# Segment sums of a Mamba mixer as two f32r matmuls over a high and a low part, and a normalisation spread over two chunks

## The chip, the cores and the metric

One NeuronCore of a Trainium2 chip runs the whole program. It has five engines that work side by side and wait for one another by semaphores: TensorE (PE: matmuls into PSUM, with PEld for its weight loads), VectorE (DVE), ScalarE (ACT), GpSimd (POOL) and SyncE (SP, which issues transfers). The metric is the device time of one run in microseconds, lower is better; a kernel's time is the median of its runs.

## The reference

Three layers on x of shape (8, 1024, 128), float32: half an expert layer, a mixer of the Mamba-2 kind, half an expert layer, each added to its input. The expert layers are alike and use the same weights. Cut to what matters here:

```python
def _L0_attn_ref(x, W_in, conv_w, conv_b, dt_bias, A_log, D, norm_w, W_out):
    zxbcdt = x @ W_in
    z, xBC = zxbcdt[..., :D_INNER], zxbcdt[..., D_INNER:D_INNER + CONV_DIM]
    dt = jax.nn.softplus(zxbcdt[..., -NHEADS:] + dt_bias)
    xBC = jax.nn.silu(_causal_depthwise_conv(xBC, conv_w, conv_b))
    ...
    A = -jnp.exp(A_log)
    decay = jnp.exp(dt * A)
    def step(h, inp):
        dec_t, dt_t, x_t, B_t, C_t = inp
        h = h * dec_t[:, :, None, None] + (dt_t[:, :, None] * x_t)[..., None] * B_t[:, None, None, :]
        y_t = jnp.einsum('bhpn,bn->bhp', h, C_t)
        return (h, y_t)
    ...
    y = ys + D[None, None, :, None] * xs
    y = _rms(y * jax.nn.silu(z)) * norm_w
    return _rms(y @ W_out) + x

x = x + 0.5 * _L0_ffn_ref(_layernorm(x), router_w, w_gate, w_up, w_down)
x = x + _L0_attn_ref(_layernorm(x), W_in, conv_w, conv_b, dt_bias, A_log, D, norm_w, W_out)
x = x + 0.5 * _L0_ffn_ref(_layernorm(x), router_w, w_gate, w_up, w_down)
```

The expert layer sends each token to the best two of eight experts.

## The kernel before

The 8192 tokens are 64 tiles of 128; a tile is also a chunk of the mixer, and 8 chunks (CT) are one sequence. The program has three blocks: the first expert layer, the mixer, the second expert layer. The change lies in the mixer alone.

The mixer doesn't scan token by token. For each chunk t and each of 4 heads it needs the decay between every pair of tokens, exp of the sum of da = dt * A between them. ACT makes `da_masked` (L1154, `mask`): for each head, the 128x128 matrix `upto` (ones on and above the diagonal) scaled by that chunk's da, one da per partition; 128x512 in all. PE multiplies `after` (ones below the diagonal) with it in one fp32 matmul (L1014, at the end of `front`), which sums da over each stretch of tokens into a PSUM bank, and ACT takes the exponential (`decay`, L1172). DVE's `mix` multiplies it with C B^T of the chunk, PE's `mid` applies the result and updates the state, and DVE's `after_mid` makes `y`, with `x_skip` (D * x) that POOL has made (L920).

What sets the order is the code itself: each engine has its own instruction stream, written out by hand as a loop over t. In the iteration of t, PE does `front(t+1)` (transposes of the chunk, C B^T, segment sums), then the first half of a conv group of the next sequence, `turn_y(t-1)`, the projection of z, the rest of the convs, `project(t-1)`, `mid(t)`; ACT does `front(t+1)` (copy to `tok`, exponential), `mask(t+2)`, `y_copy(t-1)`, conv and z copies, `out_copy(t-1)`; DVE does `mix(t+1)`, `after_mid(t)`, `residual(t+16+6)`. Into certain chunks of a sequence, by their number c in it, go larger pieces: on DVE `factors` (c = 1: the scales of three normalisations), `finish_rows` (c = 2) and `dt_end` (c = 5: softplus and da of the next sequence), on ACT the silus (c = 5). An engine that comes to a wait stands, and all that is written behind it too.

Routing for the second expert layer runs beside it, one sequence behind another: at fixed distances from a sequence's end, given by `STATS, MOMENTS, NORM, TURN, LOGITS, CHOOSE, COUNTS` (L886), its rows are normalised by ACT (L1241 to L1244, helper at L458), turned by PE (L467), copied to `r_xT` by ACT (L473) and multiplied with the router's weights. `since(t, q, STAGE)` is 0 in the chunk at which sequence q's stage falls due. NORM is 10, TURN 11 and 12: so ACT normalises the eight tiles of q in the iteration with c = 2, and PE turns four of them in each of the two that follow.

POOL makes `x_skip` for chunk t+1 in iteration t, and then issues indirect DMAs: in iterations 0 to 39 two gathers of expert outputs (L369), in 40 to 51 and 56 to 63 four scatters of routed rows (L594). `skip(t)` waits for the chunk's `tok` and for `y` of chunk t-2.

Split products in f32r (high and low part of a value in a reduced format, three or two matmuls instead of an fp32 one) are already used for the convs (L963) and the experts.

## Time and profile before

| | |
|---|---|
| median of 3 runs | 1287.68 us (1286.43 to 1287.95) |
| the profiled execution | 1287.0 us, span 1285.0 us |
| PE | busy 1051.6 us (82%) |
| DVE | busy 887.8 us (69%) |
| ACT | busy 766.0 us (60%) |
| POOL | busy 543.8 us (42%) |
| mixer | from about 415 to 977 us of the span; PE 483.4, DVE 410.4, ACT 403.0, POOL 203.1 us busy |
| segment sums L1014 | 64 matmuls in 128 records, 72.2 us |
| masks L1154 | 256 instructions, 81.1 us, mean 392 ns |

The busy time of an engine is its sum over the span. Matmul records overlap, since matmuls are pipelined: the time that one holds PE is the distance between starts, not the length of its record. A wait in square brackets at a row's end is the idle time of that engine just before the row, and what ended it.

### The profile page before, as it was taken

How to read it: one execution, taken by the hardware profiler on the slowest of the kernel's cores; microseconds unless marked ns; L12 is line 12 of the kernel's file. 1: busy time of each engine (PE TensorE's matmuls, PEld its weight loads, DVE VectorE, ACT ScalarE, POOL GpSimd, SP SyncE). 2: the span in 40 equal slices, each digit the busy share in tenths (PEclk: the TensorE clock that was granted, in tenths of full speed). 3: DMA queues.
4: the chain of work that ended last, by engine and by line, in shares of the span. 5: the costliest groups of instructions: out<-in, count | busy, mean ns of one | idle time of the engine just before them, and what ended most of it. 6: DMA issues, size and time to landing. Idle time of an engine off the chain costs nothing. (4 is left out here: it accounts for less than half of the span.)

```text
span 1285.0 us, 22928 instructions
## 1 busy us (share of the span) xinstructions
PE 1051.6 (82%) x6280; PEld 882.0 (69%) x6280; DVE 887.8 (69%) x2652; ACT 766.0 (60%) x1971; POOL 543.8 (42%) x595
## 2 busy tenths in 40 slices
PE   3487898759959989898989978897784999999950
PEld 3376787658847777776867766686563888888840
DVE  6556669538852577787686767667785776888862
ACT  5263675425536886877777774877463565555530
POOL 2660625745600323333223224562361076666665
PEclk9998999979969999999998988999787899999985
DMA  9666533334400000000000000010214244444453
GB/s 314 203 229 230 162 92 103 98 99 121 125 28 1 14 17 17 18 17 17 14 17 15 16 13 26 26 36 15 111 40 148 65 130 130 131 133 133 130 166 86
DMA packets 131591, 111.89 MB, mean 87 GB/s; under 512 B 15248, under 2 KB 116368, under 8 KB 131344
## 3 DMA queue, kind: packets, MB, share of 16 engines
q1 hardware_dynamic: 115088, 76.85, 19.4%
q0 software_dynamic: 16384, 33.59, 8.8%
q8 instruction: 58, 0.95, 0.3%
q14 instruction: 61, 0.50, 0.1%
HBM read 52.44 MB, written 57.93 MB: 86 GB/s over the span
## 5 line engine op out<-in xcount | busy, mean ns | idle before, releaser
L594 POOL DMA_INDIRECT x_dispatched<-xn_sb,row x256 | 252.1, 985 | 237.1 <-DVE row L558 118.1
L369 POOL DMA_INDIRECT f_y_in<-y_dispatched,row x176 | 166.6, 946 | 114.2 <-DVE x_sb L380 67.5
L920 POOL TENSOR_TENSOR x_skip<-tok,d_skip 128x256 f32<-128x256 f32 x64 | 41.1, 643 | 343.8 <-DVE y L1346 184.7
L963 PE MATMUL bank<-xT_high,wc_high 128*128 128x512 f32 x256 | 128.8, 503 | 3.7 <-DVE xT_low L1272 3.0
L709 PE MATMUL bank<-shared,f_hh 128*128 x312 | 86.5, 354 | 30.3 <-DVE f_yr L766 30.2
L963 PE MATMUL bank<-xT_low,wc_high 128*128 128x512 f32 x256 | 103.7, 405 | 0.0
L963 PE MATMUL bank<-xT_high,wc_low 128*128 128x512 f32 x256 | 103.5, 404 | 0.0
L743 DVE TENSOR_TENSOR f_hf<-f_sg,banks 128x512 f32<-128x512 f32 x80 | 53.9, 673 | 59.0 <-ACT f_sg L717 44.9
L717 ACT ACTIVATE e_sg<-banks 128x512 f32<-128x512 f32 x80 | 46.9, 586 | 79.9 <-PE banks L689 79.9
L717 ACT ACTIVATE f_sg<-banks 128x512 f32<-128x512 f32 x80 | 47.0, 587 | 77.3 <-PE banks L689 77.3
L369 POOL DMA_INDIRECT y_in<-y_dispatched,row x80 | 81.0, 1012 | 18.1 <-issue 13.0
L743 DVE TENSOR_TENSOR e_hf<-e_sg,banks 128x512 f32<-128x512 f32 x80 | 53.9, 674 | 45.1 <-ACT e_sg L717 41.2
L709 PE MATMUL bank<-shared,e_hh 128*128 x312 | 83.5, 344 | 1.3 <-DVE e_yr L766 1.1
L709 PEld LDWEIGHTS bank<-shared,f_hh 128*128 128x128 f32 x312 | 61.4, 197 | 32.8 <-issue 31.9
L1331 DVE TENSOR_TENSOR state<-state_decayed,bank 128x256 f32<-128x256 f32 x56 | 23.6, 421 | 86.4 <-PE bank L1032 85.7
L1154 ACT ACTIVATE da_masked<-upto,da 128x128 f32<-128x128 f32 x256 | 81.1, 392 | 0.0
L1030 PEld LDWEIGHTS bank<-x_dt,mix 128*128 128x128 f32 x512 | 71.8, 204 | 4.6 <-issue 1.0
L1014 PE MATMUL banks<-da_masked,after 128*128 128x512 f32 x128 | 72.2, 648 | 1.7 <-ACT da_masked L1154 1.7
L687 PE MATMUL banks<-shared,f_xh 128*128 x156 | 70.1, 449 | 3.2 <-DVE f_xl L758 2.4
L710 PE MATMUL bank<-shared,f_hl 128*128 x312 | 71.3, 228 | 0.0
L710 PE MATMUL bank<-shared,e_hl 128*128 x312 | 69.8, 224 | 0.0
L687 PE MATMUL banks<-shared,e_xh 128*128 x156 | 68.3, 438 | 1.8 <-issue 1.6
(281 smaller groups left out, 3283.6 us busy)
## 6 DMA issues: line engine op xcount, KB each, us to landing
f_xr<-x_dispatched SPq DMA_DIRECT2D x76, 128.0 KB, 2.3
y_dispatched<-f_yr SPq DMA_DIRECT2D x76, 128.0 KB
e_xr<-x_dispatched SPq DMA_DIRECT2D x76, 128.0 KB, 2.3
y_dispatched<-e_yr SPq DMA_DIRECT2D x76, 128.0 KB
w_split<-shared SPq DMA_DIRECT2D x8, 768.0 KB
shared<-w_split SPq DMA_DIRECT2D x8, 768.0 KB, 6.9
x_dispatched<-zeros SPq DMA_DIRECT2D x2, 2304.0 KB, 10.1
x_sb<-in_x_dram SPq DMA_DIRECT2D x8, 512.0 KB, 6.4
```

The source lines that it names most:

```text
L369: nc.gpsimd.indirect_dma_start(out=self.y_in[n % 4][k][:], out_offset=None, in_=yd_dram[self.home[t]], in_offset=bass.IndirectOffsetOnAxis ...
L594: nc.gpsimd.indirect_dma_start(out=xd_dram[g.home], in_=xn_sb[:, t, :], in_offset=None, out_offset=bass.IndirectOffsetOnAxis(ap=row[k][:, ...
L687: pe.matmul(to, high, w[:, 0:2 * H], start=True, stop=False)
L709: pe.matmul(to, self.hh[i % 2][:, 2 * u + c, :], w[:, at:at + 2 * D], start=(c == 0), stop=False)
L710: last = pe.matmul(to[:, 0:D], self.hl[i % 2][:, 2 * u + c, :], w[:, at:at + D], start=False, stop=(c == 1))
L717: nc.scalar.activation(self.sg[i % 2][:, 0:n, :], b_gu[i % 2][:].rearrange("p (u f) -> p u f", u=2)[:, 0:n, 0:H], ACT.Silu).then_inc(self. ...
L743: nc.vector.tensor_tensor(self.hf[i % 2][:, 0:n, :], self.sg[i % 2][:, 0:n, :], b_gu[i % 2][:].rearrange("p (u f) -> p u f", u=2)[:, 0:n, ...
L920: nc.gpsimd.tensor_tensor(xsd[t % 2][:], tok[t % 2][:, 0:INNER].rearrange("p (h d) -> p h d", d=HD), bc(d_skip[:].unsqueeze(2), [P, HEADS, ...
L963: last = pe.matmul(acc[:], wc[w][:, tap, k * P:(k + 1) * P], xTb[x][:, at:at + 512], start=(tap == 0 and i == 0), stop=(tap == CONV_K - 1 ...
L1014: pe.matmul(b_seg[:], after[:], dam[t % 2][:].rearrange("p h i -> p (h i)"), start=True, stop=True).then_inc(s_sg, 1)
L1030: pe.matmul(b_y[:, h * HD:(h + 1) * HD], mm[i][:, h, :], xdt[i][:, h, :], start=True, stop=True)
L1154: last = nc.scalar.activation(dam[t % 2][:, h, :], upto[:], ACT.Copy, scale=da[b % 2][:, c, h:h + 1])
```

## The change

- The fp32 matmul of the segment sums becomes two f32r matmuls into the same bank, with `after_rounded` (`after` copied once to f32r by DVE) as the stationary side: one over `da_masked`, made by ACT as before but from da's high part, and one over `da_masked_low`, from the low part, which is new.
- DVE splits da at the end of `dt_end`: `da_high` is da rounded to f32r, `da_low` the rest. ACT's mask waits for the split.
- POOL makes `da_masked_low`, one multiplication of 128x512 a chunk, ahead of `x_skip` of the same chunk. PE waits for it between the two matmuls.
- Routing's normalisation: four of the eight tiles at NORM, four one chunk later.

```diff
@@ mixer
-            dam = [tb(f"da_masked{i}", [P, HEADS, P]) for i in range(2)]
+            dam = [tb(f"da_masked{i}", [P, HEADS, P], f32r) for i in range(2)]
+            dam_low = [tb(f"da_masked_low{i}", [P, HEADS, P], f32r) for i in range(2)]
+            da_high = [tb(f"da_high{s}", [P, CT, HEADS], f32r) for s in range(2)]
+            da_low = [tb(f"da_low{s}", [P, CT, HEADS]) for s in range(2)]
+            after_r = tb("after_rounded", [P, P], f32r)
...
@@ gpsimd
+                    def mask_low(t):
+                        b, c = divmod(t, CT)
+                        pool.wait_ge(s_split, b + 1)
+                        if t >= 2:
+                            pool.wait_ge(s_sg, t - 1)
+                        nc.gpsimd.tensor_tensor(dam_low[t % 2][:], bc(da_low[b % 2][:, c, :].unsqueeze(2), [P, HEADS, P]),
+                                                bc(upto[:].unsqueeze(1), [P, HEADS, P]), ALU.mult).then_inc(s_dml, 1)
+
+                    mask_low(0)
                     skip(0)
                     for t in range(TILES):
                         if t + 1 < TILES:
+                            mask_low(t + 1)
                             skip(t + 1)
                         if SOON <= t + AHEAD + 2 < TILES:
                             combine.pool(pool, t + AHEAD + 2)
@@ tensor, front
                         pe.wait_ge(s_dm, t + 1)
-                        pe.matmul(b_seg[:], after[:], dam[t % 2][:].rearrange("p h i -> p (h i)"), start=True,
+                        pe.matmul(b_seg[:], after_r[:], dam[t % 2][:].rearrange("p h i -> p (h i)"), start=True, stop=False)
+                        pe.wait_ge(s_dml, t + 1)
+                        pe.matmul(b_seg[:], after_r[:], dam_low[t % 2][:].rearrange("p h i -> p (h i)"), start=False,
                                   stop=True).then_inc(s_sg, 1)
...
@@ scalar, mask
-                        act.wait_ge(s_da, b + 1)
+                        act.wait_ge(s_split, b + 1)
...
-                            last = nc.scalar.activation(dam[t % 2][:, h, :], upto[:], ACT.Copy, scale=da[b % 2][:, c, h:h + 1])
+                            last = nc.scalar.activation(dam[t % 2][:, h, :], upto[:], ACT.Copy,
+                                                        scale=da_high[b % 2][:, c, h:h + 1].bitcast(fp32))
...
@@ scalar, the loop
-                            if since(t, q, NORM) == 0:
+                            h = since(t, q, NORM)
+                            if h in (0, 1):
                                 act.wait_ge(s_fac, q + 3)
-                                for n in range(KS):
+                                for n in (2 * h, 2 * h + 1):
                                     r.normed(act, KS * q + n, CT * q, rstd3[:, 2 * CT:], shift2[:, CT:])
...
@@ vector, dt_end
                         dve.wait_ge(s_da, b + 1)
+                        ch(nc.vector.tensor_copy(da_high[b % 2][:], da[b % 2][:]))
+                        nc.vector.tensor_tensor(da_low[b % 2][:], da[b % 2][:], da_high[b % 2][:].bitcast(fp32), ALU.subtract
+                                                ).then_inc(s_split, 1)
...
@@ vector, ahead of the loop
+                    nc.vector.tensor_copy(after_r[:], after[:]).then_inc(s_ar, 1)
```

On POOL, in the iteration that holds the last scatters ahead of `x_skip` of chunk 49, it stands like this before (`x_skip0` is that of chunk 48, `row1` and `row2` are the two rows of each token):

```order
L920 TENSOR_TENSOR x_skip0<-tok0,d_skip 128x256
L594 DMA x_dispatched3<-xn_sb,row1 7040x128
L594 DMA x_dispatched3<-xn_sb,row2 7040x128
L594 DMA x_dispatched3<-xn_sb,row1 7040x128
L594 DMA x_dispatched3<-xn_sb,row2 7040x128
L920 TENSOR_TENSOR x_skip1<-tok1,d_skip 128x256
```

And so after the change:

```order
L927 TENSOR_TENSOR x_skip0<-tok0,d_skip 128x256
L594 DMA x_dispatched3<-xn_sb,row1 7040x128
L594 DMA x_dispatched3<-xn_sb,row2 7040x128
L594 DMA x_dispatched3<-xn_sb,row1 7040x128
L594 DMA x_dispatched3<-xn_sb,row2 7040x128
L935 TENSOR_TENSOR da_masked_low1<-da_low0,upto 128x512
L927 TENSOR_TENSOR x_skip1<-tok1,d_skip 128x256
```

The low mask of chunk 49 has come in behind the scatters that follow `x_skip` of chunk 48.

On ACT, from routing's normalisation (L458) in the iteration with c = 2 to the copy `yT` of the iteration after the next, before (L198 is the mixer's own normalisation, for the sequence after the next):

```order
L458 ACTIVATE xn_sb<-x_sb,factor_shift,factor_rstd 128x128 x8
L1165 ACTIVATE tok<-banks 128x384
L1172 ACTIVATE decay<-banks 128x512
...
L1133 ACTIVATE shared<-banks 128x260
L473 ACTIVATE r_xT<-banks 128x256 x2
L198 ACTIVATE xn_sb<-x_sb,factor_shift,factor_rstd 128x128 x4
L1165 ACTIVATE tok<-banks 128x384
L1172 ACTIVATE decay<-banks 128x512
L1154 ACTIVATE da_masked<-upto,da 128x128 x4
L1178 ACTIVATE yT<-bank 128x256
```

And after:

```order
L458 ACTIVATE xn_sb<-x_sb,factor_shift,factor_rstd 128x128 x4
L1186 ACTIVATE tok<-banks 128x384
L1193 ACTIVATE decay<-banks 128x512
...
L1153 ACTIVATE shared<-banks 128x260
L473 ACTIVATE r_xT<-banks 128x256 x2
L458 ACTIVATE xn_sb<-x_sb,factor_shift,factor_rstd 128x128 x4
L198 ACTIVATE xn_sb<-x_sb,factor_shift,factor_rstd 128x128 x4
L1186 ACTIVATE tok<-banks 128x384
L1193 ACTIVATE decay<-banks 128x512
L1174 ACTIVATE da_masked<-upto,da_high 128x128 x4
L1199 ACTIVATE yT<-bank 128x256
```

Four of the eight have moved behind `r_xT`, ahead of the four of L198.

## Rows read from the trace of the kernel before

**Rows 1.** Windows: stretch, length, then busy (count) by engine, PE's granted clock, DMA.

```profile
617.79:624.43 6.64, 6.64 (x39) 5.42 (x38) 5.51 (x17) 5.48 (x19) 2.54 (x3) 1.00 0.08 20
624.43:631.36 6.93, 6.93 (x43) 5.81 (x42) 6.06 (x18) 4.63 (x17) 2.55 (x3) 1.00 0.08 19
631.36:638.71 7.35, 7.35 (x45) 6.19 (x44) 4.17 (x12) 4.63 (x17) 2.73 (x3) 1.00 0.08 21
638.71:646.99 8.28, 7.61 (x45) 6.22 (x44) 7.44 (x41) 5.22 (x18) 2.55 (x3) 1.00 0.06 16
646.99:657.00 10.01, 8.37 (x49) 6.49 (x48) 9.59 (x27) 8.14 (x26) 2.63 (x3) 1.00 0.05 14
657.00:664.75 7.75, 7.33 (x43) 5.88 (x42) 5.75 (x18) 5.99 (x21) 2.75 (x3) 1.00 0.07 19
664.75:679.86 15.11, 10.13 (x64) 8.39 (x62) 11.62 (x36) 14.10 (x26) 4.14 (x5) 0.95 0.03 9
679.86:689.46 9.60, 9.60 (x43) 7.43 (x42) 2.71 (x7) 5.86 (x18) 0.95 (x1) 0.72 0.06 16
```

**Rows 2.** Timeline of PE: start, length, engine, line, operation, tiles, shapes.

```profile
560.01 1.02 PE L1014 MATMUL banks<-da_masked,after 128*128 128x512 f32 x2
...
561.11 0.40 PE L963 MATMUL bank<-xT_low,wc_high 128*128 128x512 f32 x1
561.35 0.40 PE L963 MATMUL bank<-xT_high,wc_low 128*128 128x512 f32 x1
```

**Rows 3.** Groups of POOL: busy us, mean ns, idle before.

```profile
L920 POOL TENSOR_TENSOR x_skip<-tok,d_skip 128x256 f32<-128x256 f32 x64 | 41.1, 643 | 343.8 <-DVE y L1346 184.7 <-ACT tok L1165 159.1
L321 POOL MEMSET zeros<- 128x512 f32 x1 | 0.5, 524 | 0.3 <-POOLq L1782 0.3
```

**Rows 4.** Timeline: DVE beside POOL's elementwise work, and one row without it.

```profile
659.97 0.42 DVE L1312 TENSOR_TENSOR x_dt<-tok,dt 128x256 f32<-128x256 f32 x1
...
666.47 0.61 POOL L920 TENSOR_TENSOR x_skip<-tok,d_skip 128x256 f32<-128x256 f32 x1 [4.66 <-ACT tok L1165]
666.50 0.29 DVE L1307 TENSOR_TENSOR g_masked<-banks,upto 128x128 f32<-128x128 f32 x1
...
666.70 0.66 DVE L1312 TENSOR_TENSOR x_dt<-tok,dt 128x256 f32<-128x256 f32 x1
```

**Rows 5.** Timeline of stretches 27 and 28: POOL, DVE and PE.

```profile
642.39 0.95 POOL L369 DMA_INDIRECT y_in<-y_dispatched,row  x1 [0.30 <-issue]
...
650.16 0.42 DVE L1346 TENSOR_TENSOR y<-y,shared 128x256 f32<-128x256 f32 x1
...
650.64 0.44 PE L1043 MATMUL bank<-ident,y 128*128 128x128 f32 x2 [1.22 <-DVE y L1346]
```

**Rows 6.** Timeline of stretches 27 to 29: ACT, and PE's projection.

```profile
646.44 3.19 ACT L458 ACTIVATE xn_sb<-x_sb,factor_shift,factor_rstd 128x128 f32<-128x128 f32 x8 [0.35 <-DVE factor_shift L1378]
...
656.51 1.64 ACT L198 ACTIVATE xn_sb<-x_sb,factor_shift,factor_rstd 128x128 f32<-128x128 f32 x4
...
660.07 0.38 ACT L1178 ACTIVATE yT<-bank 128x256 f32<-128x256 f32 x1
...
660.88 0.61 PE L1051 MATMUL banks<-w_out,yT 128*128 128x128 f32 x4
```

**Rows 7.** Timeline: PE at the end of stretch 30.

```profile
679.27 0.79 PE L1011 MATMUL banks<-shared 128*128 128x128 f32 x2 [2.59 <-DVE r_logit L488]
```

**Rows 8.** Windows: the last sequence's chunks 58 to 62, and the stretch of the router's choice.

```profile
926.48:959.76 33.28, 27.60 (x150) 20.56 (x150) 27.57 (x82) 21.68 (x73) 22.98 (x25) 0.88 0.13 43
761.15:778.05 16.90, 9.64 (x65) 7.73 (x63) 15.69 (x47) 6.05 (x19) 3.25 (x4) 0.78 0.03 8
```

**Rows 9.** Timeline of stretch 48: POOL's skip, its last scatter, PE's next segment sums.

```profile
843.15 0.61 POOL L920 TENSOR_TENSOR x_skip<-tok,d_skip 128x256 f32<-128x256 f32 x1 [3.48 <-DVE y L1346]
...
847.77 0.95 POOL L594 DMA_INDIRECT x_dispatched<-xn_sb,row  x1 [0.31 <-issue]
848.24 1.02 PE L1014 MATMUL banks<-da_masked,after 128*128 128x512 f32 x2
```

More of the change, by code:

```diff
@@ L874, in mixer @@
             s_fac = sem("m_factors")
+            s_dml = sem("m_da_masked_low")
+            s_split = sem("m_da_split")
+            s_ar = sem("m_after_rounded")
             B = BATCH
@@ L1056, in _ @@
                     pe.wait_ge(s_zz, 2)
+                    pe.wait_ge(s_ar, 1)
                     turn(0)
```

## The prediction

> **What bounds the kernel now.** The windows view cuts the 1285.0 us span at the blocks' edges: first expert layer to 415, mixer from 415 to 977, second expert layer after that. The change touches only the mixer. I call stretch t the time from the start of the segment sums (L1014) of chunk t to those of chunk t+1; it holds the loop's body for t-1. One whole sequence, stretches 24 to 31, stands in [rows 1]. Read the first number (length), then PE's busy time against it, then DVE's and ACT's. In 24, 25, 26 and 31 PE is busy for all of 6.64, 6.93, 7.35 and 9.60 us: PE bounds them, and time taken from PE there is time gained, unless DVE, busy for 5.51 and 6.06 us of 24 and 25, is the next to be late. In 27 and 28 DVE is busy for 7.44 of 8.28 and 9.59 of 10.01 us: `factors` and `finish_rows` make DVE the bound, and PE waits 0.67 and 1.64 us. In 30 PE waits 4.97 us, for ACT (14.10 of 15.11 busy) and for DVE. So the question is not what the matmul costs, but in which stretches its time is on the path, and who is the next to be late.
>
> **The segment sums.** L1014 starts at 560.01, and the second conv matmul behind it at 561.11; the conv matmuls follow one another at 0.24 us (561.11, 561.35) [rows 2]. Less the 0.24 of the first conv, the fp32 segment sum holds PE 0.86 us. The f32r conv matmuls have the same 512 columns, so two cost 0.47 to 0.48. Gain: 0.39 us a chunk, 25 us for 64 chunks if all of it were on the path. It isn't. It stays in 31 and 26, 0.8 us a sequence. In 27 to 30 PE waits for others, and an earlier segment sum only makes the wait longer. That ACT's masks are now written as f32r, and `after_rounded` made once ahead of a DVE wait, I cost at nothing.
>
> **POOL's low mask: how long.** The nearest row is `x_skip`, the same operation on 128x256: 0.61 us [rows 3, 4]. Twice that is 1.22; a MEMSET of 128x512, with no input, took 0.52 [rows 3]. So between 0.52 and 1.22; I take 1.17, near the row with the same operation and two inputs, less a little fixed part. The Trainium skill ("GPSIMD Engine Reference", "Performance versus the Vector engine") gives about 2.6 cycles an element at 1.2 GHz, an estimate of 1.1 us for 512; the sum would be half a microsecond lower a sequence by it.
>
> **POOL's low mask: what it does to DVE.** In [rows 4] `x_skip` runs from 666.47 to 667.08. DVE's L1307, one input from PSUM, runs through it in its ordinary 0.29. DVE's L1312, two inputs from SBUF, takes 0.66 instead of 0.42 and ends 0.28 after POOL: it was held until POOL was done. The same shows on L380, the two-input step of the residual, in 27 other chunks, and the Newton steps of `factors` are of the same kinds as these two. The Trainium skill ("GPSIMD Engine Reference", "Specifications") says that POOL contends with DVE instructions that have two SBUF inputs or are in a two-port mode. By that rule the few single-input steps of `factors` could be held as well. So POOL's elementwise time is DVE's too, and the mask doubles or triples it: up to 1.17 us in each stretch whose DVE is at such an operation when the mask runs. Where does it run? POOL's order is skip, two gathers, mask. In stretch 27 the second gather starts at 642.39 and ends at 643.34 [rows 5], so the mask takes 643.4 to 644.6, in the middle of the Newton steps of `factors`. DVE works without a gap from there until `y` at 650.16, for which PE's turn waits 1.22 us [rows 5]: all of the delay reaches PE, +0.95 (0.2 lies beside one-input operations). The next mask, about 654, hits `finish_rows` and `mix`; y of the chunk then is 0.0 to 0.4 late against PE, which I put into the same 0.95. In 24 and 25 the mask falls on `x_end` and `state_decayed`; DVE, with 1.13 and 0.87 us free, gets 1.2 more, so the two segment gains (0.78) are given back: 0. In 26, 29, 30, 31 it falls where DVE waits for PE: no cost.
>
> **The split of `da`.** Two chained operations on 128x32 at the end of `dt_end`, 0.2 us each. Behind them DVE reads the router's logits (L488), and PE's L1011 waits 2.59 us for that [rows 7]. On the path: +0.43 a sequence.
>
> **The normalisation in two halves.** Eight ACTIVATEs of 0.40 us, 3.19 us in one piece at 646.44 [rows 6], become four there and four one chunk later. There the first burst delays nothing that PE waits for: PE's two waits of 27 and 28 are for DVE. At the new place the four stand behind `r_xT` and ahead of the four of L198, 1.64 us at 656.51. Behind these ACT goes without a gap through tok, decay and four masks to `yT` at 660.07, which ends 0.38 later; PE's projection starts at 660.88 [rows 6]. The slack is 0.43. The second half adds 1.64, so PE waits 1.2, and more by what it gained: +1.3 a sequence. This holds for the sequences 2 to 5. In sequence 6 there is no L198 left, and the long burst delays `yT` at the chunk in front: there the halves give back 1.4 us. In 7, and in 0 and 1 that have no such step, nothing.
>
> **The sum for a steady sequence** (2, 3, 4): -0.8 + 0 + 0.95 + 0.43 + 1.3 = +1.9, three times: +5.7. Sequences 0 and 1 have no router burst and more free DVE: about ten gains of 0.39 (-3.9) against the split three times (1.3), the hold in sequence 1 (0.9) and one late mask at the start, where the gathers begin behind a late skip (1.65): 0. Between 761.15 and 778.05, where the router chooses, DVE is busy for 15.69 of 16.90 us [rows 8] and PE waits for it: the mask holds it about 1 us, and again at the second choice: +2.0.
>
> **The scatters.** For chunks 41 to 51 and 57 to 63 POOL sends four scatters between skip and mask. Skip starts at 843.15, the fourth scatter starts at 847.77 and ends at 848.72, the next segment sum starts at 848.24 [rows 9]. The mask would run from 848.8 to 850.0, and PE needs it at 848.24 - 0.39 + 0.24 = 848.09: 1.9 us late, and PE stands, with the convs behind it. The next skip waits for a `y` from before the stall, the one after that for a `y` behind it, so a stall is partly cover for its neighbour. Walked from chunk to chunk with each one's own gaps, lateness less gains is: 41 to 46 +2.1 (with the 1.3 of the halves), 48 to 53 +2.3 (with their -1.4), and in the last sequence, whose chunks are the shortest (33.28 us for five, POOL busy for 22.98 [rows 8] and each chunk to be 1.3 longer there), +4.4. Sum +8.8; between 4 and 13 for a mask of 0.52 or a POOL that also slows by its waits.
>
> **Total:** 5.7 + 0 + 2.0 + 8.8 = +16.5 us. The profiled execution took 1287.0 us, 2.0 of it outside the span, and the median of the runs is 1287.68, so nothing needs to be scaled: 1287.0 + 16.5 = 1303.5.
>
> **Rivals.** *The gain comes through.* If the mask costs nothing to DVE and fits into POOL's idle time, the 29 stretches in which PE never waits (four of the eight in [rows 1]) keep 0.39 each, 11 us, and the split takes 3.5 back: 1279.5. For it: PE is the busiest engine. Against: the held rows, and the gap of 0 at the scatters. *Small costs meet small gains:* a mask of 0.6 us halves the terms of POOL (about 12 us), and ACT's burst is covered by the lateness of DVE: 1287 + 16.5 - 6 - 5 - 3 = 1289. *The clock falls too.* The granted clock is 1.00 in stretches where PE has no gaps and 0.72 in stretch 31, behind the 4.97 us wait of 30 [rows 1]. If the new stalls of 1 to 2 us bring such a stretch in two or three more sequences, each costs some 3 us: 1312. *The change doesn't do what it says:* two f32r matmuls could take as long as one fp32, as the first conv's record of 0.80 may suggest; then 25 us less are gained, of which 8 were on the path: 1311.5, just inside the range, with 0.02 of the 0.68 below.
>
> **Chances.** Slower as summed, 1293 to 1312: 0.68. Small costs and gains, 1284 to 1293: 0.13. Gain comes through, under 1284: 0.12. Over 1312 (the clock, in more sequences): 0.07. The range reaches from 1284 to 1312, 0.81. About 0.2%, 2.6 us, is what a measurement can tell from no change: faster than 1285.1: 0.14; within 1285.1 to 1290.3: 0.08; slower: 0.78.
>
> **What the profile after would show.** Right: the segment pair 0.47 us on PE; `da_masked_low` near 1.17 us on POOL, 75 us in all; DVE operations with two SBUF inputs held up to that long; PE waits ended by `da_masked_low` in the scatter chunks and nowhere else; stretch 29 longer by over 1 us with PE waiting for `yT`; stretch 30 by 0.4. Wrong: PE waits for `da_masked_low` under 3 us in total, a mask under 0.8 us, stretch 29 not longer, or 24 and 25 shorter by 0.39 each: then the time falls to 1290 or below.

## The result, and the profile after

The changed kernel took **1319.42 us** (median of 8 runs, 1315.80 to 1323.51) beside 1287.81 for the kernel before: ratio 1.0241, 95% interval 1.0221 to 1.0262. It is slower, as forecast, but by 32 us instead of 16, and it lies 7 us above the range. The profiled execution took 1318.94 us.

The page's first part, and of the answer on the tile `da_masked_low` POOL's group (ns: least, median, most) and the waits of TensorE that it ends (us, times), in front of its weight load (PEld) and in front of its matmul (PE):

```profile
PE 1055.4 (80%) x6280; PEld 902.4 (69%) x6280; DVE 942.0 (72%) x2669; ACT 768.1 (58%) x1971; POOL 612.6 (47%) x659
...
L935 POOL TENSOR_TENSOR da_masked_low<-da_low,upto x64: 1035/1053/1482, 417.1 to 988.3; 128x512 fp32r<-128x512 f32 x64
...
  PEld banks L1033: 15.6, 13
  PE banks L1033: 11.2, 10
```

The mask is 1.05 us, 68 us in all (I took 1.17 and 75). The weight load and the matmul behind it stand for the same mask at the same time, so their waits don't add up: TensorE's matmuls stood 11.2 us for it. All of these waits but the one of chunk 2 lie in chunks 43 to 61. The windows view of the same sequence as [rows 1], stretches 24 to 31, cut at the starts of its segment sums:

```profile
626.93:633.15 6.22, 6.22 (x39) 5.41 (x39) 5.98 (x15) 5.48 (x18) 3.60 (x4) 1.00 0.08 21
633.15:640.69 7.54, 6.73 (x45) 5.73 (x43) 7.26 (x18) 4.76 (x16) 3.61 (x4) 1.00 0.06 17
640.69:647.63 6.94, 6.94 (x47) 6.17 (x45) 6.67 (x15) 4.64 (x16) 3.79 (x4) 1.00 0.09 22
647.63:656.54 8.91, 7.20 (x46) 6.19 (x45) 8.12 (x42) 5.22 (x18) 3.60 (x4) 1.00 0.06 16
656.54:666.77 10.23, 8.10 (x50) 6.58 (x49) 9.92 (x26) 6.73 (x23) 3.69 (x4) 1.00 0.05 13
666.77:675.79 9.02, 7.40 (x44) 5.73 (x43) 6.89 (x20) 7.41 (x25) 3.77 (x4) 1.00 0.06 16
675.79:692.99 17.20, 12.65 (x63) 10.68 (x63) 12.52 (x38) 14.30 (x26) 5.00 (x6) 0.80 0.03 8
692.99:701.22 8.23, 8.23 (x43) 6.99 (x43) 3.63 (x7) 5.77 (x18) 2.24 (x3) 0.79 0.07 20
```

Against [rows 1] the eight are longer by -0.42, +0.61, -0.41, +0.63, +0.22, +1.27, +2.09 and -1.37 us: +2.62, where I had summed +1.9. In stretch 24 PE has no gap and is 0.42 shorter; in 25 the gain is gone and PE stands 0.81. The largest step is in stretch 30, of which 31 gives 1.37 back: PE's work there is one segment sum less 0.39, yet its busy time is 12.65 instead of 10.13, at a granted clock of 0.80 instead of 0.95.

The same view over the whole mixer, cut at the segment sums of chunks 0, 40 and 63 (chunks 41 on are those in which POOL also scatters). Before:

```profile
419.60:761.15 341.55, 308.94 (x1698) 249.66 (x1699) 248.60 (x785) 262.89 (x727) 104.18 (x118) 0.96 0.06 16
761.15:959.76 198.61, 163.99 (x917) 130.21 (x916) 147.12 (x464) 130.81 (x384) 90.28 (x97) 0.90 0.12 41
```

After:

```profile
421.27:776.26 354.99, 305.91 (x1698) 258.05 (x1699) 288.48 (x795) 264.36 (x727) 145.92 (x158) 0.93 0.06 15
776.26:989.29 213.03, 169.55 (x917) 141.42 (x917) 160.66 (x468) 130.84 (x384) 115.71 (x120) 0.84 0.11 38
```

This is the account of the 27.9 us that the mixer grew by. 63 segment sums at the 0.39 of the prediction (stretch 24 shows 0.42) are 24.6 us shorter. PE's waiting, length less busy, grew from 67.2 to 92.6 us: +25.3. And PE's busy time, 472.9 before, is 475.5 instead of 472.9 - 24.6 = 448.4: +27.1 for the same matmuls, at a granted clock of 0.93 and 0.84 where it was 0.96 and 0.90. An estimate from these four figures says that the clock is nearly all of it: with only two levels, full (2.4 GHz) and half (1.2 GHz), they stand for 67 us at the lower level before and 118 after, and 51 us more of busy time at half speed cost 25. So two things ate the gain, each about as large as the gain itself: waiting, and a slower TensorE.

The same rows for the mixer's first two sequences, before and after:

```profile
419.60:546.44 126.84, 116.74 (x637) 94.16 (x637) 90.44 (x275) 100.57 (x274) 41.87 (x46) 0.97 0.06 17
421.27:553.63 132.36, 117.44 (x636) 99.05 (x637) 105.33 (x279) 101.30 (x273) 58.07 (x62) 0.92 0.06 16
```

Worked out in the same way, waits are +4.8 and the clock +6.9 us in sequences 0 and 1; in 2 to 4 they are +11.7 and +5.6, in 5 to 7 +8.9 and +14.5.

DVE's busy time grew by 54 us. Nearly all of that is holding: I compared each DVE step in the mixer with its own ordinary duration before. Beside the low mask 53 steps are together 54.6 us too long, 1.03 each and up to 1.5. The timeline, two engines, shows one (`state_decayed`, ordinarily 0.42), with its prelude:

```profile
644.44 1.13 POOL L369 DMA_INDIRECT y_in<-y_dispatched,row  x1 [0.30 <-issue]
...
644.66 0.42 DVE L1344 TENSOR_TENSOR x_end<-x_dt,decay 128x256 f32<-128x256 f32 x1
644.99 1.94 DVE L1353 TENSOR_TENSOR state_decayed<-state,chunk_decay 128x256 f32<-128x256 f32 x1
645.59 1.06 POOL L935 TENSOR_TENSOR da_masked_low<-da_low,upto 128x512 fp32r<-128x512 f32 x1
```

The step should have ended at 645.41, before the mask's record begins at 645.59. It ends at 646.93, 0.28 after the mask. So it was held from before the mask's record. The gather alone is not the reason: in the kernel before, 147 two-input steps of the chain from `x_dt` to `y` ran beside gathers or scatters with no `x_skip` near, and none was held.

### The profile page after: what moved, and what is told of

Read it like the earlier page. It is cut to its first block and busy times, and to the rows that moved or that the text cites. A ratio compares the mean times of both kernels' runs of the same rounds, so it can differ in the third digit from the quotient of the medians.

```text
span 1317.2 us, 23066 instructions
## 1 busy us (share of the span) xinstructions
PE 1055.4 (80%) x6280; PEld 902.4 (69%) x6280; DVE 942.0 (72%) x2669; ACT 768.1 (58%) x1971; POOL 612.6 (47%) x659
## 5 line engine op out<-in xcount | busy, mean ns | idle before, releaser
L980 PE MATMUL bank<-xT_high,wc_high 128*128 128x512 f32 x256 | 111.9, 437 | 4.1 <-DVE xT_low L1294 3.0
L980 PE MATMUL bank<-xT_low,wc_high 128*128 128x512 f32 x256 | 106.9, 417 | 0.0
L980 PE MATMUL bank<-xT_high,wc_low 128*128 128x512 f32 x256 | 106.2, 415 | 0.0
L369 POOL DMA_INDIRECT y_in<-y_dispatched,row x80 | 80.6, 1007 | 18.2 <-issue 12.8
L935 POOL TENSOR_TENSOR da_masked_low<-da_low,upto 128x512 fp32r<-128x512 f32 x64 | 67.8, 1060 | 41.0 <-DVE da_low L1323 40.0
L1174 ACT ACTIVATE da_masked<-upto,da_high 128x128 fp32r<-128x128 f32 x256 | 81.1, 392 | 1.8 <-DVE da_low L1323 1.8
L1049 PEld LDWEIGHTS bank<-x_dt,mix 128*128 128x128 f32 x512 | 75.9, 214 | 4.2
L1049 PE MATMUL bank<-x_dt,mix 128*128 128x64 f32 x512 | 72.5, 291 | 0.0
```

The costliest lines, as they stand in the source:

```text
L369: nc.gpsimd.indirect_dma_start(out=self.y_in[n % 4][k][:], out_offset=None, in_=yd_dram[self.home[t]], in_offset=bass.IndirectOffsetOnAxis ...
L935: nc.gpsimd.tensor_tensor(dam_low[t % 2][:], bc(da_low[b % 2][:, c, :].unsqueeze(2), [P, HEADS, P]), bc(upto[:].unsqueeze(1), [P, HEADS, P ...
L980: last = pe.matmul(acc[:], wc[w][:, tap, k * P:(k + 1) * P], xTb[x][:, at:at + 512], start=(tap == 0 and i == 0), stop=(tap == CONV_K - 1 ...
L1049: pe.matmul(b_y[:, h * HD:(h + 1) * HD], mm[i][:, h, :], xdt[i][:, h, :], start=True, stop=True)
L1174: last = nc.scalar.activation(dam[t % 2][:, h, :], upto[:], ACT.Copy, scale=da_high[b % 2][:, c, h:h + 1].bitcast(fp32))
```

## The experiments

"Over before" is (ratio - 1) x 1288 us, so that runs made at different times can be set side by side; an interval of about 1.5 us either way belongs to each, so a difference of two of them is known to about 2 us.

| run | low mask | normalisation | median us | ratio (95%) | over before |
|---|---|---|---|---|---|
| changed kernel | late | halves | 1319.4 | 1.0241 (1.0221 to 1.0262) | +31.0 |
| e1 | none | halves | 1289.4 | 0.9993 (0.9978 to 1.0009) | -0.9 |
| e2 | late, unread | halves | 1318.6 | 1.0217 (1.0204 to 1.0231) | +27.9 |
| e3 | late | whole | 1309.4 | 1.0150 (1.0135 to 1.0164) | +19.3 |
| e4 | early | halves | 1294.8 | 1.0039 (1.0026 to 1.0052) | +5.0 |
| e5 | none | whole | 1282.5 | 0.9961 (0.9948 to 0.9973) | -5.0 |
| e6 | none, fp32 sums | halves | 1295.0 | 1.0047 (1.0034 to 1.0060) | +6.1 |
| e7 | late, unread, fp32 sums | whole | 1320.0 | 1.0248 (1.0235 to 1.0261) | +31.9 |
| e8 | early | whole | 1287.2 | 0.9984 (0.9973 to 0.9995) | -2.1 |
| e9 | late, one input | whole | 1302.1 | 1.0101 (1.0086 to 1.0116) | +13.0 |
| e10 | early, ahead of skip | whole | 1285.1 | 0.9978 (0.9962 to 0.9995) | -2.8 |
| e11 | early, one input | whole | 1287.2 | 0.9989 (0.9980 to 0.9999) | -1.4 |
| e12 | late, two heads | whole | 1296.5 | 1.0068 (1.0055 to 1.0080) | +8.8 |
| e13 | as e9, unread | whole | 1298.2 | 1.0076 (1.0063 to 1.0090) | +9.8 |
| e14 | late to 40, then early | whole | 1295.5 | 1.0057 (1.0044 to 1.0070) | +7.3 |
| e15 | as e10 to 40, then as e8 | whole | 1286.2 | 0.9984 (0.9972 to 0.9995) | -2.1 |

### What the mask costs, and whether TensorE's wait for it does: e1, e2, e5, e7

e1, and e5 with the whole normalisation besides:

```diff
-                    mask_low(0)
...
-                            mask_low(t + 1)
...
-                        pe.wait_ge(s_dml, t + 1)
-                        pe.matmul(b_seg[:], after_r[:], dam_low[t % 2][:].rearrange("p h i -> p (h i)"), start=False,
+                        pe.matmul(b_seg[:], after_r[:], dam[t % 2][:].rearrange("p h i -> p (h i)"), start=False,
```

e2 makes only the edit on `pe` and keeps POOL's mask, which now waits for its own last but one. In all of them the low part is left out of the sums, so they are prices and not kernels to use.

> POOL makes no low mask and PE's second matmul reads the high mask again without a wait, so the low part of da is left out of the segment sums; the split of da and the two halves of the normalisation stay. Theory A (POOL's mask costs it all, through DVE's held operations and PE's waits): the rest of the change is a small gain or loss; 29 stretches keep 0.39 us, less 3.5 for the split and 3.8 for the halves: 1287.8 - 11 + 3.5 + 4 = 1284, between 1278 and 1290. Theory B (the halves and the split cost more than I gave them, or the clock falls whatever POOL does): 1295 or more.

> POOL makes the low mask as in the changed kernel, but PE doesn't wait for it: its second matmul reads the high mask again, so the low part is left out of the sums. Theory A1 (DVE's holds are the larger cost, 54 us of DVE time): still near the changed kernel, 1308 to 1316. Theory A2 (PE's late second matmul is the larger cost, 27 us of PE waits end with the mask): 1290 to 1300. What is left over the run without a mask is the price of the holds alone.

> The changed kernel without POOL's low mask (TensorE's second matmul reads the high mask again, so the low part of the sums is left out) and with the normalisation in one piece. Theory A (the halves cost some 10 us by themselves, as the run with the mask and the whole burst says): 1289.4 - 10 = 1279.5 us, which would be the matmul gain of 0.39 us in about half of the chunks less the split. Theory B (the halves cost only what my own sum gave them, 3.8 us, and the rest of their 10 us needs the late DVE of the mask): 1289.4 - 3.8 = 1285.6. Theory C (the halves cost nothing where DVE isn't late): 1289.

e7 adds to the kernel before the split of `da`, from whose high part ACT now makes its mask, and POOL's mask at the changed kernel's place:

```diff
+                    def mask_low(t):
+                        b, c = divmod(t, CT)
+                        pool.wait_ge(s_split, b + 1)
...
                         if t + 1 < TILES:
+                            mask_low(t + 1)
                             skip(t + 1)
```

> The kernel before, its fp32 segment sum left whole (reading a mask rounded to f32r, so the low part of the sums is left out), with only the split of da and POOL's low mask added at the place of the changed kernel; nobody waits for the mask. It prices the mask's presence alone. Theory A (POOL's mask holds DVE, some 1 us in every chunk, and most of it reaches the end): the run with the mask and the whole burst took 20 us over before with the matmul gain in it; without that gain 24 to 32 us over before, 1312 to 1320. Theory B (half of the slowdown is TensorE's lower clock or waits of the new order, not the hold): 8 to 14 us over before, 1296 to 1302.

The mask is the cause: taking it away gives back 31.9 us with the halves (changed kernel to e1) and 24.3 without them (e3 to e5), and adding it and the split to the kernel before costs 31.9 (e7). TensorE's own wait for it is a small part: without it the time falls by 3.1 us (e2), and by 3.2 for a shorter mask (e9 to e13, below), although 11.2 us of its matmuls' waits are put down to it (the 27 us in e2's expectation, and the 18 in e13's, count weight loads and matmuls both). Over the mixer TensorE waits no less in e2, 95.3 us against 92.6, so it stands elsewhere instead:

```profile
421.33:776.10 354.77, 305.44 (x1699) 257.96 (x1699) 288.28 (x795) 264.30 (x727) 145.65 (x158) 0.93 0.06 16
776.10:987.55 211.45, 165.53 (x917) 139.81 (x917) 167.93 (x468) 131.29 (x384) 113.47 (x118) 0.85 0.11 38
```

The wait is longest at chunk 50 of the changed kernel (PE and POOL rows of the timeline):

```profile
876.43 0.48 PE L1031 MATMUL banks<-da_masked,after_rounded 128*128 128x512 f32 x1
879.50 0.50 PE L1033 MATMUL banks<-da_masked_low,after_rounded 128*128 128x512 f32 x1 [2.59 <-POOL da_masked_low L935]
...
877.17 1.20 POOL L594 DMA_INDIRECT x_dispatched<-xn_sb,row  x1 [0.30 <-DVE y L1371]
878.39 1.06 POOL L935 TENSOR_TENSOR da_masked_low<-da_low,upto 128x512 fp32r<-128x512 f32 x1
```

It is the lateness that I had walked through at [rows 9] for chunk 49. There I had 1.9 us, and the changed kernel has 1.52; 2.59 is the most of any chunk.

e1 came out at the upper end of its theory A (1284 as summed, 1289.4 measured), e2 above A1, whose cause it bears out, e5 between A (1279.5) and B (1285.6), e7 at the upper end of A. e5 is the most that this change can gain while the split stays in: 5.0 us, of the 24.6 that the matmuls are shorter. Its rows for the mixer, and for the stretches 24, 30 and 31:

```profile
419.54:760.81 341.27, 302.39 (x1699) 256.62 (x1699) 250.00 (x795) 263.62 (x727) 103.60 (x118) 0.93 0.06 16
760.81:955.60 194.79, 156.68 (x917) 132.68 (x917) 147.09 (x468) 131.06 (x384) 89.86 (x97) 0.88 0.12 42
...
617.49:623.71 6.22, 6.22 (x39) 5.42 (x39) 5.51 (x17) 5.48 (x18) 2.54 (x3) 1.00 0.08 21
...
663.02:680.10 17.08, 11.47 (x64) 9.74 (x63) 12.04 (x38) 14.29 (x26) 4.91 (x6) 0.85 0.04 12
680.10:689.13 9.03, 9.03 (x44) 7.63 (x43) 2.57 (x7) 5.77 (x18) 0.18 (x1) 0.71 0.04 10
```

Stretch 24 keeps its 0.42. Over the whole mixer PE waits 9.8 us more than before (77.0 against 67.2), and its busy time is 459.1 instead of 448.4: 10.7 us more for the same matmuls, at 0.93 and 0.88 instead of 0.96 and 0.90. Stretch 30 is 1.97 longer than in [rows 1], at 0.85 instead of 0.95, and 31 is 0.57 shorter. So a TensorE with less to do waited more and ran longer at the lower level, without any mask. That the waits brought the lower level is argued from this; no run set the clock apart from the waits.

### What the two halves cost: e3, e6

e3 undoes them in the changed kernel; e6 makes them, and nothing else, in the kernel before:

```diff
-                            if since(t, q, NORM) == 0:
+                            h = since(t, q, NORM)
+                            if h in (0, 1):
                                 act.wait_ge(s_fac, q + 3)
-                                for n in range(KS):
+                                for n in (2 * h, 2 * h + 1):
```

> The changed kernel with routing's normalisation in one chunk again. My sum gave the halves +1.3 in sequences 2 to 5 and -1.4 in sequence 6: 3.8 us less here, 1315.6, with stretch 29 about 1.3 us shorter. If the halves do what they may be meant for, that is if they keep ACT from being late, it is slower than the changed kernel, over 1321.

> The kernel before with the normalisation in two halves and nothing else. Theory A: before + 10, about 1299 us. Theory B: before + 3.8, about 1292. Theory C: within 1 us of before. In all three the stretches with the second half behind r_xT (5 of 8 in a sequence) should be longer by 1 to 3 us with TensorE waiting for yT, and the sequence that has no L198 burst left (6) shorter by 1.4.

e3 fell by more than I expected (1309.4 against 1315.6), and e6 is midway between its theories A and B (1299 and 1292). The halves cost 11.7 us beside the late mask (changed kernel to e3), 7.1 beside the early one (e4 to e8), 6.1 in the kernel before (e6), 4.1 without a mask (e1 to e5). My sum had 3.8. Stretches 29 and 30 of e3, then of e6:

```profile
666.01:673.58 7.57, 7.13 (x44) 5.81 (x43) 7.26 (x17) 6.00 (x21) 3.59 (x4) 1.00 0.08 19
673.58:689.29 15.71, 11.38 (x63) 9.30 (x63) 13.33 (x41) 14.30 (x26) 5.14 (x6) 0.89 0.03 8
```

```profile
659.47:668.49 9.02, 7.59 (x44) 5.82 (x42) 6.24 (x18) 7.41 (x25) 3.05 (x3) 1.00 0.06 16
668.49:685.29 16.80, 11.74 (x63) 9.89 (x62) 11.67 (x36) 14.21 (x26) 4.75 (x6) 0.85 0.04 11
```

Stretch 29 is as I had worked it out from [rows 6]: 9.02 with the halves, 7.57 without. The changed kernel's timeline has the second half in front of L198 and TensorE's 1.18 us, where I had written 1.2:

```profile
666.36 1.64 ACT L458 ACTIVATE xn_sb<-x_sb,factor_shift,factor_rstd 128x128 f32<-128x128 f32 x4
667.90 1.65 ACT L198 ACTIVATE xn_sb<-x_sb,factor_shift,factor_rstd 128x128 f32<-128x128 f32 x4
...
671.45 0.38 ACT L1199 ACTIVATE yT<-bank 128x256 f32<-128x256 f32 x1
...
671.89 0.71 PE L1070 MATMUL banks<-w_out,yT 128*128 128x128 f32 x4 [1.18 <-ACT yT L1199]
```

What I had not counted comes right behind it: stretch 30 is longer too, 17.20 against 15.71 with the mask and 16.80 against 15.11 [rows 1] without. Its clock is 0.80 instead of 0.89, and 0.85 instead of 0.95. The new gap in 29 is followed by a longer time at the lower level. In e6 the whole price shows up there. Its mixer:

```profile
421.02:767.23 346.21, 312.49 (x1698) 252.74 (x1699) 249.62 (x785) 263.19 (x727) 105.81 (x118) 0.95 0.06 16
767.23:968.33 201.10, 169.15 (x917) 134.97 (x916) 146.68 (x464) 130.79 (x384) 90.52 (x97) 0.87 0.11 40
```

TensorE waits 65.7 us in all, 1.6 less than before, although stretch 29 has its new wait. It is busy for 8.7 us more with the same matmuls, at 0.95 and 0.87 instead of 0.96 and 0.90. The give-back of 1.4 in sequence 6 did not come: that sequence is 0.3 longer with the halves in both pairs.

### Place and length of the mask: e4, e8, e12, e9

e4, and e8 with the whole normalisation besides, make each mask one chunk sooner, right behind `x_skip`, where it is released by `y` and by the segment sum of two chunks before, ahead of gathers and scatters:

```diff
                     mask_low(0)
+                    mask_low(1)
                     skip(0)
...
                         if t + 1 < TILES:
-                            mask_low(t + 1)
                             skip(t + 1)
+                        if t + 2 < TILES:
+                            mask_low(t + 2)
```

> The low mask of chunk t+2 stands right behind the skip of chunk t+1, ahead of the gathers and scatters, instead of behind them. PE never waits for it then. Theory A2 (PE's waits): near 1290 to 1300. Theory A1 (holds): DVE is held for skip and mask in one piece, 1.7 us in every stretch, behind y and the first half of the residual: DVE-bound stretches stay as long, 1305 to 1315; where the hold began ahead of the mask's own start, behind a gather, that part (0.4 us) is gone: state_decayed and mix are held for 1.1 at most instead of 1.5.

> The whole computation: POOL makes each low mask one chunk earlier, right behind x_skip and ahead of gathers and scatters, and the normalisation is in one piece. Theory A: 1294.8 - 10 = 1285 us, 0.4% below before. Theory B: 1291. Theory C: 1294. If the early place only hides behind the slack that the halves make, it comes out at over 1296.

The place is worth 21.4 us (e3 to e8), and 26.0 beside the halves. e8 does all that the changed kernel does in the sums and is 2.1 us faster than the kernel before. e4 fell into the range of its theory A2, but not by that theory's reason: e2 has shown that TensorE's wait for the mask is worth 3 us. e8 is between its theories A and B. The early mask is no shorter, and DVE is held 30.6 us more than without one (57.2 for the late one). But it is held elsewhere, as e8's timeline of stretch 25 shows:

```profile
628.99 0.61 POOL L927 TENSOR_TENSOR x_skip<-tok,d_skip 128x256 f32<-128x256 f32 x1 [2.59 <-DVE y L1372]
629.14 0.61 DVE L380 SCALAR_TENSOR_TENSOR x_sb<-y_in,gate,x_sb 128x128 f32<-128x128 f32 x1
629.56 1.09 POOL L935 TENSOR_TENSOR da_masked_low<-da_low,upto 128x512 fp32r<-128x512 f32 x1
629.79 0.29 DVE L180 BATCH_NORM_STATS2 ln_stats<-x_sb 128x6 f32<-128x128 f32 x1
630.12 0.87 DVE L432 BATCH_NORM_STATS2 r_stats<-x_sb 128x6 f32<-128x128 f32 x4
```

`x_skip` holds L380 as it always did; the mask then meets steps with one input, which run through it in their ordinary time. Not every chunk is like this one: only 5 of the 64 early masks held no step at all, and `x_dt` was held in 22 and `mix` in 10, but for shorter times (8.3 and 5.2 us in all). The late mask had its place set by two gathers, and met `mix`, `state_decayed` and `y` (17.4, 12.2 and 8.4 us in all in e3). For the mixer e8 has

```profile
421.37:762.77 341.40, 301.27 (x1699) 255.93 (x1699) 263.48 (x795) 263.50 (x727) 144.82 (x157) 0.94 0.06 16
762.77:958.25 195.48, 155.35 (x917) 131.16 (x917) 162.88 (x468) 130.75 (x384) 112.56 (x118) 0.89 0.12 41
```

so the clock of the scatter chunks is back at 0.89.

The length was tried at the late place. e12 masks and multiplies two heads of four; e9 makes the whole mask from one input:

```diff
-                        nc.gpsimd.tensor_tensor(dam_low[t % 2][:], bc(da_low[b % 2][:, c, :].unsqueeze(2), [P, HEADS, P]),
+                        nc.gpsimd.tensor_tensor(dam_low[t % 2][:, 0:2, :], bc(da_low[b % 2][:, c, 0:2].unsqueeze(2), [P, 2, P]),
...
-                        pe.matmul(b_seg[:], after_r[:], dam_low[t % 2][:].rearrange("p h i -> p (h i)"), start=False,
+                        pe.matmul(b_seg[:, 0:2 * P], after_r[:], dam_low[t % 2][:, 0:2, :].rearrange("p h i -> p (h i)"), start=False,
```

```diff
-                        nc.gpsimd.tensor_tensor(dam_low[t % 2][:], bc(da_low[b % 2][:, c, :].unsqueeze(2), [P, HEADS, P]),
-                                                bc(upto[:].unsqueeze(1), [P, HEADS, P]), ALU.mult).then_inc(s_dml, 1)
+                        nc.gpsimd.affine_select(out=dam_low[t % 2][:], in_=bc(da_low[b % 2][:, c, :].unsqueeze(2), [P, HEADS, P]),
+                                                compare_op=ALU.is_ge, fill=0.0, base=0, pattern=[[0, HEADS], [1, P]],
+                                                channel_multiplier=-1).then_inc(s_dml, 1)
```

> The changed kernel with the normalisation in one piece, the low mask and its matmul for two heads of the four only (the low part of the others' sums is left out); the mask should take 0.55 us instead of 1.06. It gives the slope of the cost against the mask's length. Theory A: half of the 27 us between the kernels without and with the mask: about 1296. Theory T (a delay of DVE is covered up to some 0.5 us and costs above it): under 1290. Theory F (each hold has a fixed part, 0.5 us, in the part before the record): 1300 or more.

> The changed kernel with the normalisation in one piece, the low mask at its own place (behind the gathers and scatters), but written by POOL from one input: the triangle comes from an affine select instead of a second operand. The whole computation is done. The select should take about as long (the 128x128 one took 0.28 us, so about 1.1). Theory A1 (any elementwise work of POOL holds DVE's two-input steps as long as it runs): as the same kernel with the two-input mask, 1309 +- 2. Theory A2 (the hold needs POOL's second input): DVE runs freely, what is left is TensorE's wait behind the scatters: 1284 to 1290.

Half the mask costs 13.8 us over e5, a little over half of the full one's 24.3: as its theory A had it, the cost goes with the length. The select costs 18.0. Neither of e9's two theories is right: the one-input form holds DVE too, but it is shorter: 0.64 us where it met nothing. Where it met `mix`, e9's timeline reads:

```profile
626.92 1.12 DVE L1341 TENSOR_TENSOR mix<-decay,g_masked 128x512 f32<-128x512 f32 x1
627.36 1.18 POOL L935 TENSOR_SCALAR_AFFINE_SELECT da_masked_low<-da_low 128x512 fp32r<-128x512 f32 x1
627.97 0.85 DVE L1344 TENSOR_TENSOR x_end<-x_dt,decay 128x256 f32<-128x256 f32 x1
```

All three are stretched: `mix` by 0.44, the select by 0.54, `x_end` by 0.43.

### Which place, and which chunks: e10, e11, e13, e14, e15

e10 swaps e8's two POOL steps, so that the mask begins where `x_skip` began. e11 is e8 with e9's select. e13 is e9 with e2's edit.

```diff
-                        if t + 1 < TILES:
-                            skip(t + 1)
                         if t + 2 < TILES:
+                            if t:
+                                pool.wait_ge(s_y, t)
                             mask_low(t + 2)
+                        if t + 1 < TILES:
+                            skip(t + 1)
```

> The whole computation, normalisation in one piece, the low mask one chunk early as in the early kernel, but released by y and put ahead of x_skip instead of behind it. Same operations, same lengths, 0.6 us apart. Theory A (what the mask costs goes by which of DVE's steps it meets): it now starts where x_skip started, so it meets L380 (two inputs) in most chunks and holds it 0.7 to 1.0 us; x_skip behind it meets the statistics. Held time of about 60 us in all and 15 to 25 us over the early kernel: 1302 to 1312. Theory P (only the place relative to gathers and scatters counts, since TensorE's wait for the mask was the cost): as the early kernel, 1287 +- 2. Besides, since POOL stands idle ahead of each of these masks, no step of DVE that ends before the mask's record begins should be held; behind a gather steps were held that began up to 0.59 us before it.

> The whole computation, normalisation in one piece, the one-input select at the early place. Theory A1: as the early kernel, 1287 +- 2. Theory A2: 1282.5 to 1285, near the kernel without the mask.

> The kernel with the short select mask at its own place and the normalisation in one piece, but TensorE neither waits for the mask nor reads it (it reads the high mask again, so the low part is left out). The select kernel took 1302.1 us, 19.6 over the one without a mask (1282.5), with 18 us of TensorE's waits ended by the mask and 24 us of held steps on DVE. Theory W (TensorE's waits for the late mask are the cost of the short mask): 1285 to 1290. Theory H (the holds on DVE are the cost, TensorE would have waited for DVE in those places anyway): 1299 to 1303.

e10 missed what I expected by 17 us or more. What I said of the steps came true, as its timeline shows:

```profile
627.65 0.34 DVE L377 SCALAR_TENSOR_TENSOR x_sb<-y_in,gate,x_sb 128x128 f32<-128x128 f32 x1
627.82 1.08 POOL L935 TENSOR_TENSOR da_masked_low<-da_low,upto 128x512 fp32r<-128x512 f32 x1 [2.12 <-DVE y L1374]
628.03 1.01 DVE L380 SCALAR_TENSOR_TENSOR x_sb<-y_in,gate,x_sb 128x128 f32<-128x128 f32 x1
```

L380 is held for 0.66 in 35 chunks, 23 us. But nothing on TensorE waits for the residual: the time is e8's within the intervals. L377, in flight when the mask begins with POOL idle ahead of it, keeps its 0.34, so there the hold does not begin early. e11 took as long as e8 within the intervals, so at the early place the one-input form gains nothing. So held time has no fixed price: about 50 us of it in all cost 2 to 3 us over e5 in e8 and e10, and about 43 us cost 14 in e12 (e5 itself has some 20, beside `x_skip` mostly). e13 came out just under the range of its theory H, 9.8 us over before.

e14 keeps the late place up to chunk 40 and takes the early one from 41 on; e15 takes e10's place up to 40 and e8's behind:

```diff
+                            if t + 1 < SOON_LOW:
                                 mask_low(t + 1)
                             skip(t + 1)
+                        if SOON_LOW <= t + 2 < TILES:
+                            mask_low(t + 2)
```

> The whole computation, normalisation in one piece, two-input mask. Up to chunk 40 the mask stands behind the gathers as in the changed kernel; from chunk 41 on (the chunks whose POOL also scatters) it is made one chunk early, ahead of the scatters. Theory S (the scatter chunks carry most of the cost, in the traces 15.4 of the 22.1 us in the mixer): the mixer's first 41 chunks keep +6.7, the rest has +0.7: 1290 to 1293. Theory H (each hold costs the same wherever it is, and the scatter chunks have a third of them): 1287 + 2/3 of 22 = 1301.

> The whole computation, normalisation in one piece, two-input mask, the best place of each part: ahead of x_skip up to chunk 40 (the traces gave 3.6 us less there than behind it), behind x_skip from then on (1.7 us less there than ahead of it). If the two add up: 1281.5 to 1284, 0.4% below the kernel before. If the difference between the two places is only noise of single traces (the clock's dips fall differently in each): 1285 to 1287.

e14 falls between its theories. The early place in the scatter chunks, a third of all, takes 12.0 of the 21.4 us; the other 41 chunks hold the remaining 9.4. e15 is as fast as e8: the 3.6 and 1.7 us that single traces gave for one early place over the other did not add up, so I take them for noise.

## Why the prediction was wrong

**Right as put.** The direction and its cause: POOL's mask holds DVE, and the halves make `yT` late. 24 and 25 together are +0.19 (I had 0, but spread over both; 24 kept its gain whole), 26 is -0.41 (-0.39), 27 and 28 together +0.85 (+0.95), 29 is +1.27 (+1.3). The router's choices are +1.27 and +0.33 (+2.0 for both). The mask's length is 1.05 (1.17; the Trainium skill's page "GPSIMD Engine Reference", section "Performance versus the Vector engine", gave an estimate of 1.1, which is the nearer). Its section "Specifications", on two SBUF inputs, fits the rows: L180 and L432 run through the early mask of e8, and L380 is held by that of e10.

**Wrong, by size:**

1. *The clock, left out of the sum.* I gave it 0.07 as a rival, at 3 us for a stretch behind new stalls. By the account above it is 27.1 us of busy time. This is the step that failed. With the matmuls 24.6 us shorter, my +16.5 meant 41 us more of waiting and nothing for the clock; in the mixer the runs show 25.3 of waiting and 27.1 at a lower granted clock. I had the row for it, stretch 31 at 0.72 behind the wait of 30 [rows 1], and used it for a rival only. TensorE's busy time grew so beside the shorter matmuls alone (e5, +10.7), the halves alone (e6, +8.7) and the mask alone (e7, +14.5), so I take the clock for a way in which their gaps reach the end; that is argued. It is not the next stretch after any gap: 25 and 27 to 29 have gaps of 0.81 to 2.13 us and stay at 1.00, and the lower level comes in 30, where the waits are longest, and in 31. To these two I gave +0.4 and -0.4, and they came out at +2.09 and -1.37, +0.7 for the pair. The steady sequences 2 to 4 grew by 7.9 us in all (+5.7 in my sum), so most of the miss lies outside them, as below.
2. *The halves:* 11.7 us instead of 3.8. The first link (stretch 29) is right, the second (30, by the clock) was missing, and the give-back in sequence 6 did not come.
3. *The scatter chunks:* sequences 5, 6 and 7 grew by 5.0, 4.5 and 4.9 us; less the router's 1.6 that is 12.8, against +8.8 and my upper bound of 13. The reason I gave, that TensorE stands for the late mask, is true as a row (1.52 us at chunk 49) and small as a cause: 3 us by e2 and e13. The place costs 12.0 us here by e14, so most of it is something else that the late mask does. Of the growth in these sequences the waits are 8.9 us, where my sum meant about 20, and the clock 14.5.
4. *Sequences 0 and 1:* I set gains against costs and wrote 0; they grew by 2.7 and 2.8 us, with the granted clock at 0.92 instead of 0.97. The clock's +6.9 us is more than all of it.
5. *The hold's length:* I let it begin with the mask's record. Of the 46 steps that the mask behind a gather or scatter held, 19 would by their ordinary length have ended before the record began, and single holds reached 1.5 us. The kernel before has such a row; my [rows 4] are of an `x_skip` with POOL idle ahead of it:

```profile
931.81 0.96 POOL L594 DMA_INDIRECT x_dispatched<-xn_sb,row  x1 [0.30 <-issue]
932.38 1.06 DVE L1359 TENSOR_SCALAR newton<-ssq 128x8 f32<-128x8 f32 x1
932.80 0.62 POOL L920 TENSOR_TENSOR x_skip<-tok,d_skip 128x256 f32<-128x256 f32 x1
```

A Newton step of 0.17 us takes 1.06, begun 0.42 before `x_skip`, which stands directly behind a scatter. It has one input and was held like the two-input steps, as I had allowed for.

The split of `da` (0.18 and 0.19 us an operation, I had 0.2 each) stayed in all runs that bear on its price, so none shows what it costs. The rest, 1.7 us ahead of the first segment sum and 2.7 behind the last, lies outside the steps of the sum. In the sixteen profiled kernels other than the one before these two ran from -0.7 to +2.3 and from -0.9 to +4.8 with no order that follows the edits, so I put no cause to them. **Still open** is why in e8 and e12, whose steps on the chain from `x_dt` to `y` are held equally long (21 and 20 us in all), the time differs by 11 us; their traces have TensorE busy for 456.6 and 464.4 us in the mixer and waiting for 80.3 and 83.2, so the larger part of it came with the clock. The late place differs from the early one in three ways (behind a gather, one chunk later, beside other steps), and no run took these apart; nor could a run hold the clock fixed.

## What to carry to other kernels

Work given to POOL has a price by its place beside DVE's steps. The same mask cost 24 us behind the gathers and scatters and 3 beside `x_skip`, released by DVE's own `y`; so try that place first, though what makes it cheap is still open. In the sum for a TensorE-bound kernel give the clock a term of its own: 24.6 us less matmul were worth 5 here, with 9.8 more of waiting and 10.7 at a lower granted clock, and the halves alone (e6), which added no waiting in all, cost 6 us.

## What was not expected of the hardware

- A hold on DVE began ahead of POOL's record when POOL's step stood directly behind an indirect DMA (begun up to 0.6 us before it, 19 of 46), and never in e10 where POOL was idle ahead of the mask (56 of its 64). Beside gathers and scatters alone no two-input step of the chain from `x_dt` to `y` was held (0 of 147 in the kernel before).
- POOL's elementwise time went by the elements read: 0.61 us for 2 x 256 and 0.64 for 1 x 512 (least durations of e12 and e9), 1.04 for 2 x 512.
- A short POOL step that met a step in flight was itself stretched, 0.64 to 1.18 us. The long one (1.05) seldom was, once of 64 times in the changed kernel and ten times in e8, to 1.48 at most; else it held DVE's step to its own end and beyond.
